# A decoder layer whose first attention's keys and queries are laid out on four row groups, with 32-row score matmuls

### What is the reference?

```python
Q, K, V = X_embed @ Wq + bq, X_embed @ Wk + bk, X_embed @ Wv + bv
Q = Q.reshape(N, heads, L, dh)          # heads = 16, L = 128, dh = 16
K = K.reshape(N, heads, L, dh)
V = V.reshape(N, heads, L, dh)
scores = jnp.einsum('neax,nebx->neab', Q * scale, K)
A = jax.nn.softmax(scores, axis=2)
Out = jnp.einsum('neab,neax->neax', A, V).reshape(N, L, H)
x = x + Out @ Wo + bo
...
x = x + cross_attention(layernorm(x), ctx)      # 16 heads, masked beyond 64 tokens
x = x + experts(layernorm(x))                   # 2 of 8 experts per token
```

### Which lines change?

Keys and queries are cut into token halves. `laid_keys` and `laid_queries` become one tile for each pair, and half `half` of batch `b` goes to row group `2 * b + half`, so that a pair fills all four groups, in eight DMAs instead of four. The score matmuls take all 32 rows of a group; the 16 lower ones are zero, cleared by GpSimd. The permutation of the keys by token, which the projection's matmuls made as they read, is made by the copies out of PSUM. Heads are taken in the order 0 to 3, 8 to 11, 4 to 7, 12 to 15. The orders of loads, of GpSimd, ScalarE, VectorE and TensorE and the list of banks are changed along with it. The diff, cut to its core:

```diff
 
+def self_heads(i):
+
+    return 4 * (0, 2, 1, 3)[i]
+
+
 def self_row(u):
 
-    return 4 * (u % 2) + u // 2
+    return 4 * (u % 2) + self_heads(u // 2) // 4
...
-        keys1, queries1 = per_pair("keys1", [P, PAIR, C, TOK]), per_pair("queries1", [P, PAIR, C, TOK])
-        laid_keys, laid_queries = sb("laid_keys", [P, HEADS, TOK]), sb("laid_queries", [P, HEADS, TOK])
+        HALF = TOK // 2
+        keys1, queries1 = (per_pair(n, [P, PAIR, 2, C, HALF]) for n in ("keys1", "queries1"))
+        laid_keys, laid_queries = (per_pair(n, [P, HEADS, HALF]) for n in ("laid_keys", "laid_queries"))
...
+        def halves_of(target, g, c):
+            return target[g][:].rearrange("p b h c t -> p (b h) c t")[:, :, c, :]
+
+        def by_half(name, g):
+            return held(name, g)[:, 0:TOK2].rearrange("p (q t) -> p q t", t=HALF)
+
+        def keys_by_token(g, c):
+
+            return halves_of(keys1, g, c).rearrange("p q (t e) -> p q t e", e=8)
+
+        def by_token(name, g):
+            return held(name, g)[:, 0:TOK2].rearrange("p (q e t) -> p q t e", e=8, t=8)
...
             def lay(name, g, natural, to):
+                if name == "k1":
+                    wait_alone(sp, laid_clear, 2 * (g + 1))
                 wait_alone(sp, emptied[f"{name}a"], g + 1)
                 wait_alone(sp, emptied[f"{name}b"], g + 1)
                 for b in range(PAIR):
-                    row = (PAIR * g + b) * QUADRANT
-                    sp.dma_start(to[row:row + HD], natural[g][:, b]).then_inc(laid[name][g], 16)
+                    for half in range(2):
+                        row = (2 * b + half) * QUADRANT
+                        sp.dma_start(to[g][row:row + HD], natural[g][:, b, half]).then_inc(laid[name][g], 16)
...
             load_x(0)
+            load_x(1)
             load_first(0)
-            load_x(1)
             load_column_biases()
             load_first(1)
             load_first(2)
@@ -364,9 +387,9 @@
             load_later()
             load_row_biases()
             load_router()
+            load_context(1)
             lay_k1(0)
             lay_q1(0)
-            load_context(1)
             load_plain()
             load_experts(0)
...
+            def clear_laid(g):
+                for laid_tile in (laid_keys[g], laid_queries[g]):
+                    nc.gpsimd.memset(laid_tile[:], 0.0).then_inc(laid_clear, 1)
...
+            make_numbers()
+            clear_laid(0)
             make_ident()
+            clear_rsum()
             clear_v2(0)
-            clear_rsum()
-            make_numbers()
+            make_falling()
             clear_v2(1)
-            make_falling()
+            make_mask()
             invert_deviation(1, 0)
-            make_mask()
             invert_deviation(1, 1)
+            clear_laid(1)
...
-            def copy_first(name, g, target):
+            def copy_first(name, g, to, source):
                 act.wait_ge(bcol_ready, len(COLUMN_BIASES))
                 act.wait_ge(filled[f"{name}a"], g + 1)
-                nc.scalar.activation(target[g][:, :, 0, :], channels(f"{name}a", g), ACT.Identity, bias=column_bias(name, 0))\
-                    .then_inc(emptied[f"{name}a"], 1)
+                nc.scalar.activation(to, source, ACT.Identity, bias=column_bias(name, 0)).then_inc(emptied[f"{name}a"], 1)
 
             def copy_k1_first(g):
-                copy_first("k1", g, keys1)
+                copy_first("k1", g, keys_by_token(g, 0), by_token("k1a", g))
 
             def copy_q1_first(g):
-                copy_first("q1", g, queries1)
+                copy_first("q1", g, halves_of(queries1, g, 0), by_half("q1a", g))
...
+            make_spreads()
             make_halves()
-            make_spreads()
             statistics1(0)
+            normalize1(0)
             statistics1(1)
-            normalize1(0)
+            normalize1(1)
             split_low("k1")
-            normalize1(1)
             low_h1(0)
+            scale_biases()
             split_low("q1")
-            scale_biases()
+            low_c(0)
...
-                order = "p (b e t) -> p b t e" if name == "k1" else "p (b e t) -> p b e t"
                 for k, (wp, xp) in enumerate(PRODUCTS):
                     for c in range(C):
                         last = nc.tensor.matmul(to, W[name][:, wp, c, m * P:(m + 1) * P],
-                                                turned[:, xp, c, :].rearrange(order, b=PAIR, e=HEADS),
+                                                turned[:, xp, c, :],
                                                 start=(k == 0 and c == 0), stop=(k == 2 and c == C - 1))
...
-                    pe.wait_ge(laid["k1"][g], 16 * PAIR)
-                    pe.wait_ge(laid["q1"][g], 16 * PAIR)
+                    pe.wait_ge(laid["k1"][g], 32 * PAIR)
+                    pe.wait_ge(laid["q1"][g], 32 * PAIR)
                 for b in range(PAIR):
                     wait(pe, *freed_before(f"s{2 * j + b}", g))
                 for k in range(4):
                     for b in range(PAIR):
-                        e, row = 4 * j + k, (PAIR * g + b) * QUADRANT
-                        keys = laid_keys[row:row + HD].rearrange("r c (t e) -> r (c t) e", e=HEADS)[:, :, e]
+                        e = self_heads(j) + k
+                        row = (2 * b + e // 8) * QUADRANT
+                        keys = laid_keys[g][row:row + QUADRANT].rearrange("r c (t e) -> r (c t) e", e=8)[:, :, e % 8]
                         last = nc.tensor.matmul(held(f"s{2 * j + b}", g)[:, k * P:(k + 1) * P], keys,
-                                                laid_queries[row:row + HD, :, 8 * e:8 * e + 8], start=True, stop=True)
+                                                laid_queries[g][row:row + QUADRANT, :, e % 8 * 8:e % 8 * 8 + 8], start=True, stop=True)
...
             warm_up(3)
+            turn_c(0)
             turn_h1(1)
             project_k1(0, 0)
             project_k1(0, 1)
@@ -1395,32 +1423,31 @@
             project_q1(1, 1)
             project_k1(1, 0)
             project_k1(1, 1)
-            turn_c(0)
+            project_k2(0)
+            project_v2(0)
             self_scores(0, 0)
             self_scores(0, 1)
             self_scores(0, 2)
             project_v1(0)
-            project_v1(1)
+            self_scores(0, 3)
             self_weights(0, 0)
+            self_scores(1, 0)
             self_weights(0, 1)
-            self_scores(0, 3)
-            self_scores(1, 0)
             self_weights(0, 2)
             self_weights(0, 3)
+            project_v1(1)
             self_scores(1, 1)
             self_weights(0, 4)
-            project_k2(0)
+            self_scores(1, 2)
             self_weights(0, 5)
             self_weights(0, 6)
-            project_v2(0)
             self_weights(0, 7)
             turn_c(1)
```

More of the change, by code:

```diff
@@ L207, in decoder_layer @@
         rsum_clear, w_copied, w_turned = sem("rsum_clear"), sem("w_copied"), sem("w_turned")
+        laid_clear = sem("laid_clear")
         v2_clear, spreads_ready = sem("v2_clear"), sem("spreads_ready")
@@ L458, in invert_deviation @@
                 nc.gpsimd.tensor_tensor(rstd[k][g][:], rstd[k][g][:], minus_half[:], ALU.pow).then_inc(ln_rstd[k], 1)
+            make_numbers()
+            clear_laid(0)
             make_ident()
+            clear_rsum()
             clear_v2(0)
-            clear_rsum()
-            make_numbers()
+            make_falling()
             clear_v2(1)
-            make_falling()
+            make_mask()
             invert_deviation(1, 0)
-            make_mask()
             invert_deviation(1, 1)
+            clear_laid(1)
+            residual1(0)
+            residual1(1)
             split_experts_high(0)
@@ L471, in _ @@
             split_experts_high(1)
-            residual1(0)
-            residual1(1)
             split_experts_low(1)
@@ L477, in _ @@
             split_experts_high(4)
-            split_experts_high(5)
             split_experts_low(2)
@@ L481, in _ @@
             split_experts_low(4)
+            split_experts_high(5)
+            invert_deviation(2, 0)
             split_experts_low(5)
+            residual2(0)
             split_experts_high(6)
+            split_experts_high(7)
             split_experts_low(6)
-            split_experts_high(7)
             split_experts_low(7)
-            invert_deviation(2, 0)
-            residual2(0)
             invert_deviation(2, 1)
@@ L524, in high_h3 @@
                 high("turn_h3", g, turned_h3[g])
-            def copy_first(name, g, target):
+            def copy_first(name, g, to, source):
                 act.wait_ge(bcol_ready, len(COLUMN_BIASES))
                 act.wait_ge(filled[f"{name}a"], g + 1)
-                nc.scalar.activation(target[g][:, :, 0, :], channels(f"{name}a", g), ACT.Identity, bias=column_bias(name, 0))\
-                    .then_inc(emptied[f"{name}a"], 1)
```

(135 more changed lines are left out.)

### What does the profiler show before the change?

The page is one execution under the profiler, slowest core; times in us unless marked ns, Lnnn a source line. Parts: engine busy times, 40 slices in busy tenths (PEclk is TensorE's granted clock), DMA queues, the critical chain, the costliest instruction groups (busy, mean ns, idle before and its releaser), DMA issues.

```text
span 128.4 us, 2750 instructions; the slowest of 8 cores (125.8 to 128.4 us)
## 1 busy us (share of the span) xinstructions
PE 115.1 (90%) x858; PEld 90.6 (71%) x858; DVE 86.0 (67%) x333; ACT 71.9 (56%) x313; POOL 42.1 (33%) x62
## 2 busy tenths in 40 slices
PE   5919997699999999999998979979799999999990
PEld 2306996699887888787755847657577788688870
DVE  6467283184655176529369988799996888828853
ACT  3103364079278299445909989599899440340520
POOL 7730000029989993002300033000200065440670
PEclk9995999655775698559999999999999999999999
DMA  2996049999950500000000000000000000011002
GB/s 82 190 270 239 0 95 100 300 176 118 255 192 5 154 10 0 5 0 0 0 3 0 0 8 0 0 5 0 0 5 5 0 0 3 3 38 41 5 0 82
DMA packets 5422, 7.66 MB, mean 60 GB/s; under 512 B 800, under 2 KB 3360, under 8 KB 5408
## 3 DMA queue, kind: packets, MB, share of 16 engines
q1 hardware_dynamic: 5408, 7.49, 25.7%
HBM read 5.91 MB, written 0.52 MB: 50 GB/s over the span
## 4 chain that ended last, share of the span: by engine, by line
PE 71%; DVE 14%; issue 5%; DMA 4%; ACT 3%; SPq 1%; DVEq 0%
PE bank L1379 14%; PE bank L1202 14%; PE bank L1296 11%; PE bank L1308 5%; DMA x_in<-x 4%; PE bank L1259 4%; PE bank L1153 4%; DVE bank L907 4%; PE bank L1334 3%; ACT e L590 3%; PE bank L1270 3%; PE bank L1230 3%; DVE stats L731 2%; PE bank L1365 2%; PE bank L1349 2%
## 5 line engine op out<-in xcount | busy, mean ns | idle before, releaser
L574 ACT ACTIVATE e<-bank,nmax 128x128 f32<-128x128 f32 x64 | 22.6, 393 | 12.6 <-PE bank L1308 8.4
L590 ACT ACTIVATE e<-bank,nmax 128x128 f32<-128x128 f32 x64 | 22.5, 398 | 4.3 <-DVE nmax L907 4.2
L1379 PE MATMUL bank<-w_experts,turned_h 128*128 128x512 f32 x96 | 23.6, 398 | 0.0
L1379 PEld LDWEIGHTS bank<-w_experts,turned_h 128*128 128x128 f32 x96 | 17.7, 188 | 3.7 <-issue 0.2
L907 DVE CUSTOM_DVE_ANT_0 bank<-bank,mask 128x128 f32<-128x128 f32 x64 | 16.4, 322 | 1.7 <-PE bank L1325 1.4
L443 POOL TENSOR_TENSOR y<-y,scaled 128x256 f32<-128x256 f32 x14 | 10.3, 733 | 21.5 <-DVE y L995 17.5
L458 POOL TENSOR_TENSOR rstd<-rstd,minus_half 128x2 f32<-128x2 f32 x6 | 4.3, 714 | 38.6 <-DVE rstd L738 38.6
L1296 PE MATMUL bank<-laid_queries,laid_keys 16*128 16x128 f32 x128 | 14.9, 417 | 1.9 <-issue 1.9
L836 DVE TENSOR_REDUCE nmax<-bank 128x4 f32<-128x512 f32 x16 | 10.5, 680 | 8.3 <-PE bank L1296 8.3
L1296 PEld LDWEIGHTS bank<-laid_queries,laid_keys 16*128 16x128 f32 x128 | 13.5, 304 | 3.1 <-issue 3.0
L590 ACT ACTIVATION_READ_ACCUMULATOR e<-bank,nmax 128x1 f32 x64 | 15.2, 237 | 0.0
(11 more groups left out here) (123 smaller groups left out, 201.1 us busy)
## 6 DMA issues: line engine op xcount, KB each, us to landing
expert_raw<-experts SPq DMA_DIRECT2D x8, 256.0 KB, 7.3
e<-w_split SPq DMA_DIRECT2D x3, 256.0 KB, 6.3
x_in<-x SPq DMA_DIRECT2D x2, 256.0 KB, 4.4
c_in<-ctx SPq DMA_DIRECT2D x2, 256.0 KB, 6.1
e_t<-w_split SPq DMA_DIRECT2D x1, 512.0 KB, 7.9
laid_keys<-keys SPq DMA_DIRECT2D x4, 128.0 KB, 5.9
laid_queries<-queries SPq DMA_DIRECT2D x4, 128.0 KB, 7.0
w_o<-w_out SPq DMA_DIRECT2D x1, 512.0 KB, 11.2
```

The costliest lines, as they stand in the source:

```text
L574: last = nc.scalar.activation(e1[:, n % SLOTS, k, :], held(f"s{u}", g)[:, k * P:(k + 1) * P], ACT.Exp, bias=nmax1[g][:, u, k:k + 1], scale ...
L590: last = nc.scalar.activation(e2[:, n % SLOTS, k, :], held(f"c{u}", g)[:, k * P:(k + 1) * P], ACT.Exp, bias=nmax2[g][:, u, k:k + 1], scale ...
L1379: last = nc.tensor.matmul(held(f"f{f}", g), turned_h3[g][:, xp, c, b * TOK:(b + 1) * TOK], WE[:, wp, c * EX // 2 + f // PAIR, :], start=(k ...
```

### What were the times without the change?

| | before |
|---|---|
| time, median of 3 (lowest to highest) | 130.5 us (129.3 to 130.51) |
| the profiled execution's own time | 130.17 us |
| its span, slowest core (all cores) | 128.4 us (125.8 to 128.4) |
| TensorE matmul busy | 115.1 us, 90% |
| VectorE busy | 86.0 us, 67% |
| ScalarE busy | 71.9 us, 56% |
| GpSimd busy | 42.1 us, 33% |
| packets of the DMA queue of the program | 5408, 7.49 MB |
| score matmuls (L1296) | 128, busy 14.9 us |

### What was expected?

TensorE was taken to set the end until about 60 us. Key projection, gap and clock gave 130.5 - 2.5 - 1.0 - 1.5 = 125.5 us, range 121.0 to 130.0.

### What happened to the run time?

The edit cost 3.8% of the run time.

| | before | after |
|---|---|---|
| time, median (lowest to highest) | 130.5 us (129.3 to 131.45) | 135.26 us (134.35 to 135.33) |
| ratio to before | | 1.0377, 95% interval 1.0326 to 1.0428 |
| the profiled execution's own time | 130.17 us | 135.33 us |
| its span, slowest core (all cores) | 128.4 us (125.8 to 128.4) | 133.5 us (129.1 to 133.5) |
| TensorE matmul busy | 115.1 us | 117.1 us |

The kernel became 3.8% slower, where 3.8% faster was forecast. The loss is there before the first score.

The account below looks back on a forecast made before the run.

Parts of the forecast that it names:

- GpSimd's four clears lie off the path: GpSimd's clearing of the laid tiles: claimed to lie off the path, with no term in the sum.
- The key projection: First term, TensorE's 24 key matmuls: reading tokens in order instead of strided takes about 2.5 us off the path.
- The wait ahead of the scores: Second term, 1.89 us gap before first scores: filled with context projections; laying ends 0.5 to 1 us later, about 1 us gained.
- The clock: Third term, value projection behind the scores: faster if 32 rows count for more than 16; 1.5 us counted as likely.
- The chain behind 60 us: Chain of waits after 60 us, mixing engines: expected shifted, not lengthened.
- The strongest way to the other side: Shorter laying pieces hold DMA queues, scores start 3 to 4 us later, clock falls: 132.5 us; slower by over 1% 0.08.

### Why was the prediction wrong?

**The main cause.** GpSimd's four clears of 128x1024 elements cost 5.1 us: with the score matmuls on the 16 filled rows the kernel took 134.65 us with the clears and 129.56 us without them. That is all of the loss from 130.5 to 135.26 us. The first two (2.15 us) delay the identity by 1.8 us, on which VectorE's first work waits, and with it both normalizations. The last two (2.9 us) run against the normalization of the second pair and stretch it: 0.73 us without clears, 2.21 us with these two alone, 3.16 us on most cores of the changed kernel. The first key projection began at 16.2 us instead of 12.0 us. Its first twelve matmuls took 2.55 us on the slowest core at a granted clock of 0.58, against 1.67 us at 1.00 without clears, which adds most of another us ahead of the first score.

**"GpSimd's four clears lie off the path": this step failed.** The prediction put them at nothing and they cost 5.1 us. I read the path from the chain of before, where no GpSimd clear stood, and took GpSimd's free time as room. But that chain held a DMA wait for the second pair's input, 1.97 us on VectorE. The change loads this input earlier, and no wait of VectorE on a DMA stands at the start of the changed kernel, so that a delay by GpSimd reaches TensorE in full. And GpSimd's work also costs where nobody waits for its result: with GpSimd's new start put into the kernel before and its clears on columns that nothing reads, the second normalization, a tensor-scalar operation on SBUF, took 1.96 us instead of 0.73 us and the kernel 131.92 us instead of 130.05 us. The Trainium skill, page "SBUF — State Buffer", section "Who interferes with whom", says that a VectorE operation in a two-port mode and a GpSimd operation contend for a shared pair of ports, which the one that issues first holds for its whole instruction while the other is blocked. The trace agrees: with the last two clears alone the normalization began 0.1 us behind the first of them and took 2.21 us instead of 0.73 us, ending 0.5 us after the second clear.

**The key projection, 2.5 us off the path by reading the tokens in order: right in size, but little of it reached the time.** Twelve matmuls at a granted clock of 1.00 fell from 2.78 to 1.60 us, so 2.4 us for 24. The Trainium skill, page "SBUF — State Buffer", section "Door 1: The DMA port swizzle", says that reads which leave a 16-byte line of SBUF at each element pay a penalty. The strided token reads, 2.78 us for twelve matmuls against 1.60 us in order, agree. Yet even without clears the first score came at 23.1 us by the median, in the kernel before at 23.4 us, since TensorE, done earlier, waited longer for the laid keys and queries: 2.41 us on the slowest core, behind 24 more matmuls. In the changed kernel itself the first twelve took 2.55 us: TensorE had stood idle for 1.64 us just before, and the granted clock was 0.58.

**The wait ahead of the scores, 1 us of gain by putting the context projections into it: missed.** It was 1.89 us before and 1.85 us after, with 24 more matmuls ahead of it. The mis-sized step is the laying, counted as 0.5 to 1 us longer. Twice as many DMAs take twice as long to issue, 2.5 us for keys and 2.5 us for queries against 1.27 and 1.18 us: 2.5 us longer in all, which uses up the earlier start of the laying in the kernel without clears.

**The clock, 1.5 us for a faster projection behind 32-row scores: wrong.** With the clears kept, the granted clock was 0.71 in the first scores and 0.50 in the value projection behind with 32 rows, 0.72 and 0.50 with 16 rows. The first twelve value matmuls took 2.86 us, 238 ns each, where the kernel before needed 208 ns each at 0.56. The rows changed nothing that the clock shows in these stretches.

**The rest.** The chain behind 60 us was shifted, as foreseen, but later and not earlier. From the last score to the last expert matmul the median core needed 70.9 us after and 72.8 us before; this gain of the new order stood in no term, and it hides part of the loss at the start. The strongest way to the other side that I named, contention of short DMA pieces, was not the one: a laid piece of keys landed in 3.5 us and one of queries in 3.1 us, against 5.9 and 7.0 us for the larger ones before. Without clears and with twice as many layings the kernel took 129.56 us, 0.4% less than before.

### What carries over to other kernels?

A helper engine's idle share says nothing about its first microseconds: look at what the first instructions of the slow engines wait for, and keep clears, constants and anything not needed soon behind them. Ask of each operation put on GpSimd which VectorE operation will run beside it, and allow for a longer one: here 1.5 us more for two tensor-scalar operations beside two clears of 0.95 us. When a change moves loads as well, first take the old DMA wait out of the chain and see what would stand there then.

### What did the runs show of the hardware?

- A score matmul costs the same with 16 and 32 rows: 15.7 us for 128, a weight load 331 ns in both. With the old layout, keys 16 elements apart instead of 8, a load was 305 ns and the 128 took 14.9 us. The finer stride was the slower one; why was not tried. The first 48 scores went the other way: 4.48 us in after, 5.57 us in before, and 4.54 us without clears at a granted clock of 0.50. The order of heads over the row groups also differs between the layouts, and neither was tried alone.
- The scores hardly feel TensorE's clock. In after 16 of them took 2.21 us at a granted clock of 0.50 and 2.11 us at 1.00, in before 2.03 us at 0.50 and 1.93 us at 1.00, while 24 value matmuls took 5.0 us at 0.56, 208 ns each, against 133 ns for a query matmul at 1.00.
- One issue of a laying DMA holds the SP queue for 0.55 to 0.65 us (once 0.78 us), of 128 KB as of 64 KB, so halving the pieces doubled the time of issuing.
